# Four-layer transformer stack: another order into the second expert layer and at the head of the third layer, weight quantising dealt out by single steps, and other tiles ahead of the ends of tile norms

## The edit

- Plan: the quantising of the weights is no longer seven whole tiles in experts 2 and 6; its 63 steps stand in the order by two behind each down piece from expert 2 on. In experts 0 and 4 one up tile of the next expert goes ahead of the weave of the second turn with the down pieces; in experts 1 and 5 one up tile goes ahead and the down pieces come first in that weave.
- Ahead of the experts of layer 1: the scalings of the first half are issued earlier, the second add and its turn later; the low part of the first half is taken before the last weighting of the attention; the clock-keeping matmuls of the tail go, and six stand at one step.
- Head of layer 2: the tables BD3 and the context's sums are made with the first quantising step; the context's part is multiplied once for all batches (8 rows, with the bias), copied by ScalarE to CR, and spread by one matmul a batch; the two halves are turned back separately with this and the keys between them; clock-keeping matmuls stand between the parts; GpSimd makes the keys' blocks by groups between the norms.

The diff (new semaphores and the moved BD3 and CR declared; the steps of `quantise_step` are those of the old `quantise`):

```diff
@@ -158,7 +158,7 @@
     o = order[1]
     u, s = up(0, 0), group("spec0", 1, 0, 0, TH)
     o += u[0:1] + chain("late_scale") + u[1:2] + chain("late_stats") + u[2:4] + chain("late_norm") + s[0:2] + second
-    wq = [dict(kind="quantise", layer=1, i=i) for i in range(7)]
+    wq = [dict(kind="quantise", layer=1, i=i, k=k) for i in range(7) for k in range(9)]
     for e in range(E):
         spec = lambda kind, h, n, **m: group(kind, 1, e, h, n, **m)
         nxt = up(e + 1, 0) if e + 1 < E else []
@@ -172,30 +172,35 @@
             new = strips(E0P + e + 1)
         if e % 4 == 2 and e + 2 < E:
             new = new + strips(E0P + e + 2, ("inner",))
-        q = []
-        if e in (2, 6):
-            q, wq = wq[:4], wq[4:]
         if e % 4 == 0:
             o += weave(s[2:] if e == 0 else spec("spec0", 0, TH), up(e, 1), new[:4])
             k = route() if e == 0 else []
             o += k[0:1]
             o += weave(spec("spec0", 1, TH), spec("turn", 0, 4, buf=2, hi="act"), new[4:], k[1:])
-            o += weave(spec("turn", 1, 4, buf=3, hi="act"), down(e, 0), nxt[:2])
+            o += nxt[:1] + weave(spec("turn", 1, 4, buf=3, hi="act"), down(e, 0), nxt[1:2])
             o += weave(nxt[2:], down(e, 1))
         elif e % 4 == 1:
             o += weave(spec("spec1a", 0, 2, buf=2, hi="act"), up(e, 1), new[:3])
             o += weave(spec("spec1b", 0, TH), spec("spec1a", 1, 2, buf=3, hi="act"), new[3:])
             o += weave(spec("spec1b", 1, TH), spec("turn", 0, 4, buf=2, hi="act"), nxt[:2])
-            o += weave(spec("turn", 1, 4, buf=3, hi="act"), down(e, 0), nxt[2:3])
+            o += nxt[2:3] + weave(down(e, 0), spec("turn", 1, 4, buf=3, hi="act"))
             o += weave(nxt[3:], down(e, 1))
         elif e % 4 == 2:
-            o += weave(spec("spec2", 0, 4, buf=2, hi="act"), up(e, 1), new[:2], q[:2])
-            o += weave(spec("spec2", 1, 4, buf=3, hi="act"), down(e, 0), new[2:], q[2:])
+            o += weave(spec("spec2", 0, 4, buf=2, hi="act"), up(e, 1), new[:2])
+            o += weave(spec("spec2", 1, 4, buf=3, hi="act"), down(e, 0), new[2:])
             o += weave(nxt, down(e, 1))
         else:
             o += weave(up(e, 1), new)
             o += down(e, 0)
             o += weave(nxt, down(e, 1))
+
+    spread_out = []
+    for s in order[1]:
+        spread_out.append(s)
+        if s["kind"] == "down" and s["e"] >= 2:
+            spread_out += wq[:2]
+            wq = wq[2:]
+    order[1] = spread_out + wq
 
     x = [(e, h) for e in range(E) for h in range(2)]
     for n in range(len(x) + 2):
@@ -378,7 +383,7 @@
         OT = ATT3[:, 3072:4096]
         U0T = ATT2[0:R0, 2048:2048 + T]
         VP0 = ATT3[0:R0, 0:B * KC]
-        CSB = ATT2[:, 0:T]
+        CR = G[0:B, 0, 0:D]
 
         QA = ATT[:, 0:T]
         QC = ATT[:, 1024:2048]
@@ -417,7 +422,7 @@
         W2S = [sb("W2S0", [128, I2]), sb("W2S1", [128, I2])]
         W2Q = over("W2Q", 3, [128, 2 * I2 + 3 * D])
         WQK = sb("WQK", [128, 3 * DK])
-        BD3 = nc.alloc_sbuf_tensor_at("BD3", [128, 3, D], fp32, offset=hidden_at + 2 * hidden_bytes + 4 * 3072)
+        BD3 = G[:, 1, 0:3 * D].rearrange("p (m d) -> p m d", m=3)
         WO3 = sb("WO3", [128, D])
         BO3 = sb("BO3", [1, D])
         RW3 = sb("RW3", [128, E])
@@ -707,10 +712,12 @@
             rstd(6)
             rstd(7, 8, 9)
             mixture(1)
+            pool.wait_ge(k3_ready, 2)
+            head_keys(3, K3T, range(2))
             rstd(10, 11)
-            pool.wait_ge(k3_ready, 2)
-            head_keys(3, K3T, range(B))
+            head_keys(3, K3T, range(2, 5))
             rstd(12, 13, 14, 15)
+            head_keys(3, K3T, range(5, B))
             for b in range(2, B):
                 for s in BEFORE[3][3 * b - 6:3 * b - 3]:
                     low_part(s)
@@ -863,9 +870,9 @@
                         high_part(BEFORE[3][i - 2])
                     if not first and i == 6:
                         scaled(2, 1, X, XN)
-                    if not first and i == TH * NG + WEIGH_LAG - 2 + 4:
+                    if not first and i == TH * NG + WEIGH_LAG - 2 + 2:
                         scaled(3, 0, X, XN)
-                    if not first and i == TH * NG + WEIGH_LAG - 2 + 9:
+                    if not first and i == TH * NG + WEIGH_LAG - 2 + 8:
                         scaled(4, 0, XN, XM)
                     if not first and i in (4, 5, 7, 9):
                         bias_row((4, 5, 7, 9).index(i))
@@ -929,6 +936,8 @@
 
             mixture(1, 1)
 
+            act.wait_ge(cr_full, 1)
+            copy(CR, PS[1][0:B, 0:D]).then_inc(cr_ready, 1)
             for i in range(2):
                 act.wait_ge(k3_full, i + 1)
                 copy(K3T[:, i * 4 * KC:(i + 1) * 4 * KC], PS[2 + i][:, 0:4 * KC]).then_inc(k3_ready, 1)
@@ -1146,7 +1155,7 @@
                     elif kind == "second":
                         low_of_xt(n, (1,))
                     elif kind == "quantise":
-                        quantise_weights(i)
+                        quantise_weights(i, s["k"])
                     elif kind == "gate_up":
                         bank = ring_bank(layer, j + 1)
                         k = s["dve"] - 1
@@ -1245,7 +1254,7 @@
                     moments(0, XN)
                 elif i == 7:
                     variances(4, 0)
-                elif i == 8:
+                elif i == 10:
                     step(stream_plus_norm(0))
 
             def attention(first, layer):
@@ -1299,6 +1308,8 @@
                     if g0 <= g < g0 + B * NG and g % NG == NG - 1:
                         evacuate(g)
                     g = g0 + i - WEIGH_LAG + 1
+                    if layer == 1 and g == g0 + B * NG - 1:
+                        low_of_xt(1, (0,))
                     if g >= g0 and g % NG == NG - 1:
                         weighted(g // NG)
                     if layer == 1:
@@ -1306,24 +1317,34 @@
                         first_half_normed(i - (TH * NG + WEIGH_LAG - 2))
                 settle()
 
-            def quantise(src, n, parts=128, scratch=None):
+            def quantise_step(k, src, n, parts=128, scratch=None):
 
                 nb = n // QB
                 p = slice(0, parts)
                 blk = lambda x: x.rearrange("p (b k) -> p b k", k=QB)
                 per = lambda i: QS[p, i, 0:nb].rearrange("p (b o) -> p b o", o=1).to_broadcast([parts, nb, QB])
-                now(v.tensor_reduce(QS[p, 0, 0:nb], blk(src), AX.X, ALU.max, apply_absolute_value=True))
-                now(v.tensor_scalar(QS[p, 0, 0:nb], QS[p, 0, 0:nb], 1.0 / 6.0, 1e-12, ALU.mult, ALU.max))
-                now(v.reciprocal(QS[p, 1, 0:nb], QS[p, 0, 0:nb]))
                 m, q = (x[p, 0:n] for x in (scratch or (QA, QC)))
-
-                now(v.scalar_tensor_tensor(blk(m), blk(src), 1.0 - 2.0 ** -23, per(1), ALU.mult, ALU.mult))
-
-
-                now(v.tensor_scalar(q.bitcast(u32), m.bitcast(u32), 0x7F800000, None, ALU.bitwise_and))
-                now(v.tensor_scalar(q, q, 1.5 * 2.0 ** 22, 1.5 * 2.0 ** 22, ALU.mult, ALU.max))
-                now(v.tensor_tensor(m, m, q, ALU.add))
-                now(v.tensor_tensor(m, m, q, ALU.subtract))
+                if k == 0:
+                    now(v.tensor_reduce(QS[p, 0, 0:nb], blk(src), AX.X, ALU.max, apply_absolute_value=True))
+                elif k == 1:
+                    now(v.tensor_scalar(QS[p, 0, 0:nb], QS[p, 0, 0:nb], 1.0 / 6.0, 1e-12, ALU.mult, ALU.max))
+                elif k == 2:
+                    now(v.reciprocal(QS[p, 1, 0:nb], QS[p, 0, 0:nb]))
+                elif k == 3:
+                    now(v.scalar_tensor_tensor(blk(m), blk(src), 1.0 - 2.0 ** -23, per(1), ALU.mult, ALU.mult))
+                elif k == 4:
+                    now(v.tensor_scalar(q.bitcast(u32), m.bitcast(u32), 0x7F800000, None, ALU.bitwise_and))
+                elif k == 5:
+                    now(v.tensor_scalar(q, q, 1.5 * 2.0 ** 22, 1.5 * 2.0 ** 22, ALU.mult, ALU.max))
+                elif k == 6:
+                    now(v.tensor_tensor(m, m, q, ALU.add))
+                else:
+                    now(v.tensor_tensor(m, m, q, ALU.subtract))
+
+            def quantise(src, n, parts=128, scratch=None):
+
+                for k in range(8):
+                    quantise_step(k, src, n, parts, scratch)
 
             def scaled_back(dst, n, parts=128, scratch=None):
                 nb = n // QB
@@ -1333,20 +1354,33 @@
                 scale = QS[p, 0, 0:nb].rearrange("p (b o) -> p b o", o=1).to_broadcast([parts, nb, QB])
                 return v.tensor_tensor(blk(dst), blk(m), scale, ALU.mult)
 
-            def quantise_weights(i):
-
-                if i == 0:
+            def quantise_weights(i, step):
+
+                if i == 0 and step == 0:
+                    now(v.tensor_reduce(CS[:, :], CT[:, :].rearrange("p (b k) -> p b k", b=B), AX.X, ALU.add))
+                    v.tensor_scalar(CS[:, :], CS[:, :], 1.0 / KC, None, ALU.mult).then_inc(cs_ready, 1)
```

(86 more changed lines are left out.)

## What the kernel has to compute

```python
# layer 1, feed-forward: 8 experts, top 2; experts 0,4 / 1,5 / 2,6 have an inner block of their own
nx = _ln(x, ln_g, ln_b)
h1 = _gelu(einsum('th,ehf->etf', nx, up_W) + up_b)
s0 = _gelu(_ln(einsum('etf,efg->etg', h1[i0], spec0_W) + spec0_b, ln0_g, ln0_b))
t1 = _gelu(einsum('etf,efg->etg', h1[i1], spec1a_W) + spec1a_b)
s1 = _ln(einsum('etg,egf->etf', t1, spec1b_W) + spec1b_b, ln1_g, ln1_b)
s2 = _gelu(einsum('etf,efg->etg', h1[i2], spec2_W) + spec2_b)
out_e = einsum('etf,efh->eth', h2, down_W) + down_b
y = einsum('eth,te->th', out_e, w) + x
...
# layer 2, mixing with the context's mean
part1 = einsum('bld,ed->ble', x1, W1)
part2 = einsum('bld,ed->be', x2, W2) / x2.shape[1]
return part1 + part2[:, None, :] + b
...
# layer 2, feed-forward: blocks of 16 are quantised to 4 bits and scaled back, inputs and weights alike
gate, y = fp4_linear(x, w_gate), fp4_linear(x, w_up)
return fp4_linear(silu(gate) * y, w_down)
```

## Baseline

| | |
|---|---|
| time, median of 3 runs | 742.43 us (742.23 to 744.95) |
| the profiled execution: time, span | 743.6 us, 741.9 us |
| granted TensorE clock, mean | 0.958 |
| TensorE matmul, busy | 668.3 us (90%) |
| VectorE, busy | 477.2 us (64%) |
| ScalarE, busy | 437.2 us (59%) |
| GpSimd, busy | 182.5 us (25%) |
| chain that ended last | TensorE 65%, VectorE 20%, ScalarE 7%, issue 4%, GpSimd 2% |

### One profiled run, no edit

One profiled execution on the slowest core, in us unless ns is written; L12 is line 12 of the kernel. 1 busy time (PEld: TensorE's weight loads), 2 busy tenths in 40 slices (PEclk: granted clock), 3 DMA queues, 4 the chain that ended last, 5 costly groups with the idle time before them and its releaser, 6 DMA issues.

```text
span 741.9 us, 10203 instructions
## 1 busy us (share of the span) xinstructions
PE 668.3 (90%) x3566; PEld 488.7 (66%) x3575; DVE 477.2 (64%) x1093; ACT 437.2 (59%) x819; POOL 182.5 (25%) x215
## 2 busy tenths in 40 slices
PE   5889999997798898898989988998799997889997
PEld 1589996564466666676767776766464664667775
DVE  2477675585447567547554765476994863569996
ACT  4356454876436658657358485544226673887873
POOL 3414000540124041223341512024002101124531
PEclk9989999999789999999999999997999999899999
DMA  5112002020002000102020110010000100110001
GB/s 136 48 30 61 1 1 72 1 86 2 0 3 79 5 15 29 59 13 85 15 64 9 53 33 0 1 47 0 1 1 12 47 3 0 29 29 29 1 0 29
DMA packets 27361, 20.98 MB, mean 28 GB/s; under 512 B 5409, under 2 KB 22571, under 8 KB 27311
## 3 DMA queue, kind: packets, MB, share of 16 engines
q1 hardware_dynamic: 26591, 20.29, 9.2%
q10 hardware_dynamic: 720, 0.04, 0.1%
HBM read 19.80 MB, written 0.52 MB: 27 GB/s over the span
## 4 chain that ended last, share of the span: by engine, by line
PE 65%; DVE 20%; ACT 7%; issue 4%; POOL 2%; DMA 1%; ACTq 0%; DVEq 0%; POOLq 0%
PE PS L1457 57%; PE PS L1697 3%; PE PS L1563 2%; ACT XN L746 1%; DVE SN L1137 1%; DVE ST L1011 1%; PE PS L1614 1%; PE PS L1719 1%; DVE H2l L1179 1%; DVE H1l L1179 1%; POOL WL L642 1%; ACT H1h L836 1%; ACT PS L839 1%; DMA GW<-in_L_gate_T 1%; PE PS L1478 1%
## 5 line engine op out<-in xcount | busy, mean ns | idle before, releaser
L642 POOL TENSOR_TENSOR WL<-RAW,WH 128x512 fp32r<-128x512 f32 (+2 forms) x76 | 89.3, 1191 | 152.9 <-ACT WH L730 152.5
L1179 DVE TENSOR_TENSOR H2l<-PS,H2h 128x512 fp32r<-128x512 f32 x72 | 48.9, 688 | 63.1 <-ACT PS L839 62.8
L730 ACT ACTIVATE ATT<-PS 77x512 f32<-77x512 f32 (+5 forms) x92 | 46.9, 534 | 39.8 <-PE PS L1890 15.7
L634 POOL TENSOR_TENSOR RSTD<-VE,MHALF 128x4 f32<-128x4 f32 x18 | 18.4, 1024 | 200.5 <-DVE VE L1021 164.8
L1457 PE MATMUL PS<-H1h,WH 128*128 128x512 f32 x146 | 61.4, 421 | 6.9 <-DVE H1l L1179 6.9
L1457 PE MATMUL PS<-XTh,WH 128*128 128x512 f32 x128 | 53.8, 420 | 11.8 <-DVE XTl L1039 5.7
L660 POOL TENSOR_TENSOR XT<-XT,YW 128x512 f32<-128x512 f32 x24 | 32.2, 1344 | 118.2 <-DVE YW L1116 118.2
L1457 PE MATMUL PS<-H1l,WH 128*128 128x512 f32 x146 | 58.5, 401 | 0.0
L1457 PE MATMUL PS<-H1h,WL 128*128 128x512 f32 x146 | 58.2, 399 | 0.0
L1457 PE MATMUL PS<-XTh,WL 128*128 128x512 f32 x128 | 52.5, 410 | 0.0
L1457 PE MATMUL PS<-XTl,WH 128*128 128x512 f32 x128 | 52.3, 409 | 0.0
(11 more groups left out here) (251 smaller groups left out, 1681.2 us busy)
## 6 DMA issues: line engine op xcount, KB each, us to landing
RAW<-in_L_ffn_spec_W SPq DMA_DIRECT2D x4, 1024.0 KB, 5.6
RAW<-in_L_ffn_w SPq DMA_DIRECT2D x16, 256.0 KB, 3.0
RAW<-in_L_ffn_up_W SPq DMA_DIRECT2D x8, 256.0 KB, 2.8
RAW<-in_L_ffn_down_W SPq DMA_DIRECT2D x8, 256.0 KB, 3.3
RAW<-in_L_ffn_spec1a_W SPq DMA_DIRECT2D x2, 512.0 KB, 4.4
RAW<-in_L_ffn_spec1b_W SPq DMA_DIRECT2D x2, 512.0 KB, 6.1
RAW<-in_L_ffn_wg SPq DMA_DIRECT2D x4, 176.0 KB, 2.6
RAW<-in_L_ffn_wu SPq DMA_DIRECT2D x4, 176.0 KB, 2.6
```

The lines of the kernel that those rows point to most:

```text
L634: step(g.tensor_tensor(RSTD[:, c], VE[:, c], MHALF[:, c], ALU.pow))
L642: g.tensor_tensor(lo, RAW[0:r["rows"], r["raw"] + s["c0"]:r["raw"] + s["c1"]], hi.bitcast(fp32), ALU.subtract).then_inc(lo_done, 1)
L730: return s.activation(o, i, ACT.Copy)
L1179: v.tensor_tensor(lo, full, hi.bitcast(fp32), ALU.subtract).then_inc(split_done, 1)
```

## Expected

TensorE was taken to set the pace in most of the kernel, but to wait where the change acts. Gains of 7, 3, 1.5 and 4 us sum to 15.5: 742.4 - 15.5 = 726.9, predicted 727 us, between 719 and 737.

## On the chip

The kernel now needs 2.6% less time.

The changed kernel takes 723.67 us (722.4 to 724.99, 4 runs) against 742.42 us: 0.9743 of the time before, 95% interval 0.972 to 0.9767. That is 18.75 us less. The profiled execution spans 722.9 us after 741.9 us.

The account below looks back on a forecast made before the run.

Parts of the forecast that it names:

- Quantising: Layer 2's weight quantising: 63 steps dealt out, two behind each down-projection, mostly fit VectorE's idle time; 7 us gained, clock included.
- The first step with the table building: First dealt-out quantising step: a new lump with the table building in it; no size of its own given.
- Tile norms: Experts 0, 1, 4 and 5: tiles put ahead fill part of TensorE's 7.5 us wait for normalised tiles; 3 us gained.
- Second expert layer: First tile's 1.55 us wait for its low part: subtraction runs before the last weighting, norm chain shortens less; 1.5 us gained.
- Head of the third layer: 2.1 us gap before context matmuls and eight of sixteen matmuls (3.4 us) go, some given back; 4 us gained.
- The strongest way to the other side: 63 quantising steps of 0.37 us, 23 us, delay splits TensorE needs, exposed in full against 15.5 us gained: 749.9 us.

## Afterwards

### Why the prediction was right

727 us was predicted, between 719 and 737; the time is 723.67 us. The direction and the size hold: 15.5 us were summed up, 18.75 us came. The main cause is the one that was named first: the quantising of layer 2's weights, done in whole tiles of nine steps on VectorE, held back the low part that TensorE needed next. With whole tiles put back, the changed kernel takes 0.9894 of the time of the kernel before instead of 0.9743, which is 11.2 us more; the dealing out alone, put into the kernel before, gains 7.7 us of 742.42 us. That the total came so near is partly luck: 3 us counted for tile norms did not come, and what came above the count elsewhere made up for it, 1.45 us of it in a start that was not changed. Nor do the parts add up one by one: taken back singly, the four parts cost 11.2, 1.8, 8.2 and 5.5 us, 26.7 in all, more than the 18.75 us of the whole change, and some of it stands in stretches that the part taken back does not touch. Term by term:

- **Quantising, predicted 7 us.** Right in kind, too small. From expert 1 to expert 7 the kernel before takes 189.4 us, the changed one 178.8 us, with whole tiles put back 188.5 us, and with the dealing out alone 180.15 us: 9.3 to 9.7 us. What was undersized is the clock. The prediction counted 7 us out of 9.3 us of idle time that it had read, "clock included", and gave the clock no price of its own. When TensorE was given dummy products during two of the waits behind whole tiles, those low parts came no earlier, but the stretch was 4.7 us shorter: granted clock 1.00 throughout where it had been 0.93 and 0.92 in the two parts that hold the whole tiles. So of the 9.7 us that the whole tiles cost there, about half is slower matmuls behind the waits; the other half is put down to the waits themselves. The Trainium skill (TensorE: Matmul & The Clock Gate, section "HAM oscillation — how this bites in real kernels") says that waits between groups of products can let the clock fall, so that the next ones start slow; the trace agrees: in the 3.34 us behind a wait of 3.04 us the granted clock was 0.57 of 2.4 GHz, behind the same wait filled with dummies 1.00.
- **The first step with the table building.** Feared as a new lump; it costs nothing visible. The stretch of experts 1 and 2 that holds it takes 35.94 us with the tables in it and 35.94 us in the kernel with the dealing out alone, which has no tables there.
- **Tile norms, predicted 3 us.** This step failed. The prediction took 3 of the 7.5 us of waits for normalised tiles as time to be won. They did fall to 2.2 us, but with nothing put ahead of the norm ends they are back at 7.5 us and the experts take 222.8 us instead of 223.35 us. In expert 0 the sum of two waits is 4.09 us without the tile ahead and 4.10 us with it: TensorE waits for the chain through VectorE and ScalarE in either order, only elsewhere. In the later experts the waits for normalised tiles are 1.1 instead of 5.7 us with the tiles ahead, but the waits for low parts 5.3 instead of 3.1 us, and what is left of the difference shows in no shorter stretch. The 1.8 us that the kernel without the tiles ahead is slower in all lie within the uncertainty, and 1.7 us of them come from a stretch of layer 3 that is the same in both.
- **Second expert layer, predicted 1.5 us** for a wait of 1.55 us that goes and a norm chain that shortens less. That wait is gone, and from the first score of the attention to the first weighing of the experts 2.65 us are gained in the two traces. The first low part comes 5.8 us earlier relative to the first score, but 3.1 us are given back: TensorE waits 3.26 us instead of 1.89 for the second low part of expert 0's hidden tiles, ScalarE being busy with a norm, and the granted clock in the last 50 us up to the first weighing is 0.93 instead of 0.97. With the old order ahead of the experts put back the kernel loses 8.2 us, of which 1.9 us in its trace stand in the start that no change touches; how much of the rest is the order and how much the places where the clock fell is open.
- **Head of the third layer (layer 2 counted from 0), predicted 4 us:** a gap of 2.1 us, and eight of sixteen context products at 0.42 us each, less 1.5 us given back. Right: 4.5 us between the traces, and 5.5 us lost with the old head put back. Both terms of the sum show, the second by another count: the products of the context start before the last add ends instead of 2.1 us behind it, and ten of them are left, not eight, but the eight that spread the context take 2.05 us together, 0.26 us each. With the old head the clock in that stretch is 0.66, with the new one 0.88. What the clock-keeping products alone give or cost there was not tried.
- **The strongest way to the other side** was that the 63 steps delay the splits by up to 23 us. They cost little: one wait of 2.02 us, described below, is the largest behind them. The 0.37 us a step came from the mean of one group that mixes shapes; of the nine steps of a whole tile with GpSimd idle each took 0.17 to 0.29 us, 2.3 us together, while steps beside GpSimd took 1 us and more.

1.45 us of the difference of the spans stand in the first 38 us, where nothing was changed. The same unchanged start took 36.2 to 38.3 us in the kernels that were run, so that share belongs to no term.

### What to carry to other kernels

A long piece of work for later, put whole into the queue of an engine that feeds TensorE, cost waits here (about 5 us) and nearly as much again (4.7 us) in the matmuls that followed at the lower clock; dealt out in single steps it was close to free. A wait that disappears from a list of waits is worth something only if the stage gets shorter: compare the stage between two equal events before counting it. Predict such gains with the granted clock of the stretch beside the idle time.

### What the runs showed of the hardware

The quantising steps are not free of GpSimd, dealt out or not. On VectorE a step on 128x128 values took 0.23 to 0.29 us in a whole tile of the kernel before with GpSimd idle; when GpSimd takes low parts of weights at the same time, each takes about as long as GpSimd's instruction, as the timeline of the changed kernel shows (start, us):

```profile
322.87 3.81 POOL L647 TENSOR_TENSOR WL<-RAW,WH 128x512 fp32r<-128x512 f32 x3 [2.12 <-ACT WH L737]
322.96 1.30 DVE L1336 TENSOR_SCALAR W2S<-W2S 128x128 uint32<-128x128 uint32 x1
324.29 1.22 DVE L1338 TENSOR_SCALAR W2S<-W2S 128x128 f32<-128x128 f32 x1
325.54 1.28 DVE L1340 TENSOR_TENSOR W2S<-W2S 128x128 f32<-128x128 f32 x1
326.86 0.29 DVE L1342 TENSOR_TENSOR W2S<-W2S 128x128 f32<-128x128 f32 x1
```

Three instructions of GpSimd take 3.81 us, the three steps beside them 1.30, 1.22 and 1.28 us; the next, with GpSimd idle, 0.29 us. In the kernel before, one small step of a whole tile took 0.98 us beside GpSimd and 0.17 us without it, so about 0.8 us in the chain that ended a wait of 3.03 us go with GpSimd. The Trainium skill (SBUF — State Buffer, section "SBUF: two separate sides") says that VectorE, in some of its modes or with two SBUF inputs against a GpSimd instruction that reads SBUF, and GpSimd take one pair of ports in turn, for a whole instruction; the trace agrees. A few us later, in every kernel traced with dealt-out steps, TensorE waits once in these experts for a low part of weights, which it does there for at most 0.31 us with whole tiles:

```profile
337.21 0.50 PE L1483 MATMUL PS<-XTh,WH 128*128 128x512 f32 x1 [2.02 <-POOL WL L647]
```

Shortly ahead of that low part GpSimd had itself stood idle for 4.75 us, until VectorE had weighed; in the kernel before it stood idle there too, for 5.36 us. That the steps delay GpSimd's part there is argued from this order of events; it was not tried by itself, and the cause of the wait stays open. The granted clock in the 3.8 us behind this wait was 1.00.

The clock also moves where no code differs. In layer 3, the stretch between the second and the third weighing took 5.95 us at a clock of 1.00 in the changed kernel and 7.67 us at 0.78 in the one with nothing put ahead of the norm ends, though the products are the same. One such place is worth 1.7 us, as much as the smaller terms here, so a part of a change of this size can't be judged by the whole time alone.
